# Interleaved score rows, and a new order around the attention projection

**Profile.** The page is one execution under the profiler, slowest core; times in us unless marked ns, Lnnn a source line. Parts: engine busy times, 40 slices in busy tenths (PEclk is TensorE's granted clock), DMA queues, the critical chain, the costliest instruction groups (busy, mean ns, idle before and its releaser), DMA issues.

```text
span 570.1 us, 16742 instructions
## 1 busy us (share of the span) xinstructions
PE 521.4 (91%) x4700; PEld 334.7 (59%) x4700; DVE 421.2 (74%) x1116; ACT 359.2 (63%) x786; POOL 388.0 (68%) x852
## 2 busy tenths in 40 slices
PE   3999997617999999999999999999999999999995
PEld 2555454304666666666666666666666666666663
DVE  6789995424777887787777878777777887787852
ACT  1667675304766676776666767776666777766662
POOL 1667785603777777777777777777777777777763
PEclk9999998756999999999999999999999999999999
DMA  7599899993979898989797988989798989893211
GB/s 225 174 257 297 291 249 233 206 169 58 132 112 135 119 144 111 140 115 147 122 147 112 127 126 114 138 106 140 117 144 111 141 106 144 138 148 67 60 32 37
DMA packets 144898, 81.09 MB, mean 142 GB/s; under 512 B 101818, under 2 KB 130272, under 8 KB 144864
## 3 DMA queue, kind: packets, MB, share of 16 engines
q1 hardware_dynamic: 144864, 80.69, 86.1%
HBM read 56.12 MB, written 23.76 MB: 140 GB/s over the span
## 4 chain that ended last, share of the span: by engine, by line
PE 66%; issue 10%; ACT 8%; POOL 5%; DMA 4%; SPq 4%; DVE 2%; ACTq 0%; POOLq 0%; DVEq 0%
PE qbank L588 13%; PE pvbank L521 11%; PE qbank L570 8%; PE bank L485 8%; PE pvbank L529 7%; PE bank L504 7%; PE bank L510 4%; ACT onT L679 4%; PE qbank L415 3%; PE qbank L556 3%; POOL qp L834 2%; DMA qin<-q_scratch 2%; ACT pm L647 2%; POOL rs L825 1%; SPq L316 1%
## 5 line engine op out<-in xcount | busy, mean ns | idle before, releaser
L771 DVE TENSOR_REDUCE mx<-bank 128x3 f32<-128x432 f32 (+1 forms) x384 | 199.6, 547 | 54.9 <-PE bank L485 54.5
L647 ACT ACTIVATE pm<-bank 128x512 f32<-128x512 f32 x256 | 153.6, 600 | 25.4 <-PE bank L504 19.5
L485 PE MATMUL bank<-kg,qs 113*128 113x144 bf16 x1024 | 121.8, 231 | 6.3 <-DVE mx L771 3.5
L485 PEld LDWEIGHTS bank<-kg,qs 113*128 113x128 bf16 x1024 | 79.6, 99 | 44.8 <-issue 25.2
L663 ACT COPY x2T<-qbank 128x256 f32<-128x256 f32 x64 | 23.8, 372 | 111.8 <-PE qbank L556 111.8
L504 PE MATMUL bank<-qs,kg 116*128 116x256 bf16 x512 | 78.3, 274 | 13.9 <-DMA qs<-mt 13.8
L778 DVE STREAM_TRANSPOSE ot<-pvbank 128x512 f32<-128x512 f32 x64 | 45.9, 717 | 45.8 <-PE pvbank L529 45.8
L588 PE MATMUL qbank<-wf,onT 128*128 128x256 f32 x256 | 72.4, 405 | 7.6 <-ACT onT L679 1.9
L861 POOL TENSOR_TENSOR mp<-mx,zero 128x16 bf16<-128x16 f32 x64 | 14.1, 220 | 89.7 <-DVE mx L771 89.7
L521 PE MATMUL pvbank<-pm,vm 128*32 128x256 f32 x1024 | 69.3, 389 | 1.4 <-issue 1.4
L570 PE MATMUL qbank<-wcen,x2T 128*128 128x256 f32 x256 | 69.3, 393 | 0.9 <-ACT x2T L663 0.9
(11 more groups left out here) (76 smaller groups left out, 798.7 us busy)
## 6 DMA issues: line engine op xcount, KB each, us to landing
qin<-q_scratch SPq DMA_DIRECT2D x96, 256.0 KB, 6.2
q_scratch<-qp SPq DMA_DIRECT2D x16, 768.0 KB
vm<-v_scratch SPq DMA_DIRECT2D x64, 144.0 KB, 4.4
xt<-in_x SPq DMA_DIRECT2D x16, 512.0 KB, 5.1
xr<-in_x SPq DMA_DIRECT2D x32, 256.0 KB, 6.3
out_y<-ob SPq DMA_DIRECT2D x32, 256.0 KB, 3.6
kt<-k_scratch SPq DMA_DIRECT2D x96, 24.0 KB
k_scratch<-kp SPq DMA_DIRECT2D x16, 96.0 KB
```

Of the source, the lines that this page charges most:

```text
L485: mm = pe.matmul(tile[:, (i - first) * GWIN:(i - first + 1) * GWIN], qs[0:KMASK, u % RING, g, 8 * hp:8 * hp + 8].rearrange("k h q -> k (h ...
L647: act.activation(pm[:, par, 2 * j:2 * j + 2].rearrange("p g c -> p (g c)"), tile[:, :], ACT.Exp, scale=SCALE).then_inc(s_ex, 1)
L771: dve.tensor_reduce(mx[:, u % 2, first:past], sbank[j % 2][:, 0:(past - first) * GWIN].rearrange("p (k c) -> p k c", c=GWIN), AX.X, ALU.ma ...
```

**Old kernel.**

- median of 3 runs: 572.37 us
- profiled execution: 571.9 us, span 570.1 us
- granted TensorE clock, mean: 0.968
- busy TensorE, VectorE, GpSimd, ScalarE: 521.4, 421.2, 388.0, 359.2 us
- TensorE busy from 200 to 300 us, from 300 to 400 us: 98.05, 97.97 us
- the same, from 105 to 130 us (seam of the phases): 6.57 us
- projection after attention (L588), share of the chain of waits, 300 to 360 us: 17.0%
- last norm's matmul (L570), the same: 13.8%, 0.92 us each time
- onT copy (L679), the same: 5.0%

**Reference program.**

```python
n1 = layernorm(x)                       # no affine part, eps 1e-5
q = (n1 @ Wq.T).reshape(b, t, 16, 16); k = n1 @ Wk.T; v = n1 @ Wv.T
logits = einsum('btnh,bsh->bnts', q, k) / 4
probs = softmax(where(abs(t - s) <= 64, logits, -1e30))
x = x + einsum('bnts,bsh->btnh', probs, v).reshape(b, t, 256) @ Wf.T + bf
h = layernorm(x)
y = x + h @ W.T + b + h @ (up_aux @ (lora_up @ (lora_down @ down_aux))).T
```

**Change tried.** The 96 rows are ordered (d, copy) instead of (copy, d), in the loads of queries and of keys alike. The loads of the first two tiles are spread over other steps of phase 1. On VectorE the normalisation comes right after the transposed output, before the row maxima of the step. On TensorE the transposes of the normalised output follow the last norm's matmul, and the projection goes between the fourth and fifth group of scores, into columns 256 to 511 of the first half of `pvbank` instead of into `dbank`; VectorE adds x to it ahead of the last two maxima. The values matmuls wait for that addition. On ScalarE the onT copy comes ahead of the last norm's scaling, and the copy into `qs` comes behind the last exponential, `ex(4)`, instead of ahead of it.

```diff
@@ -168,6 +168,7 @@
         qbank = ctx.enter_context(nc.psum_tensor("qbank", [P, FC, 512], F32))
         pvbank = ctx.enter_context(nc.psum_tensor("pvbank", [P, 2, 512], F32))
         wbank = pvbank[:, 0]
+        wfbank = pvbank[:, 0, 256:512]
         sbank, tbank, trbank, dbank = bank[0:2], bank[2:4], qbank[:, 0], qbank[:, 1]
 
         s_early = sem("s_early")
@@ -302,8 +303,8 @@
 
 
 
-            Q_ROWS = ((0, 0), (HD, 0), (2 * HD, 0), (3 * HD, 1), (4 * HD, 1), (5 * HD, 2))
-            K_ROWS = ((0, 0), (HD, 1), (2 * HD, 2), (3 * HD, 1), (4 * HD, 2), (5 * HD, 2))
+            Q_PART = (0, 0, 0, 1, 1, 2)
+            K_PART = (0, 1, 2, 1, 2, 2)
 
             def q_load(t, par, first, past):
 
@@ -312,9 +313,10 @@
 
                         wait(sp, s_qs, BPT * (t - 1))
                         wait(sp, s_qin, 16 * Q_DMAS * t)
-                    for row, part in Q_ROWS[first:past]:
+                    for copy in range(first, past):
+                        part = Q_PART[copy]
                         sp.dma_start(
-                            qin[row:row + HD, par].rearrange("d (h c) t -> d h (c t)", c=FC).bitcast(BF16),
+                            qin[copy:KROWS:Q_DMAS, par].rearrange("d (h c) t -> d h (c t)", c=FC).bitcast(BF16),
                             q_scr[bass.ds(t, 1), :, part * FC:(part + 1) * FC].rearrange(
                                 "o (d h) c t -> d (o h) (c t)", d=HD)).then_inc(s_qin, 16)
 
@@ -324,8 +326,8 @@
                     at = key_block(t * BPT)
 
                     wait(sp, s_kc, BPT * (t - 1) + 1)
-                    for row, part in K_ROWS:
-                        sp.dma_start(kt[row:row + HD, par].bitcast(BF16).rearrange("d (j t) -> d j t", t=P),
+                    for copy, part in enumerate(K_PART):
+                        sp.dma_start(kt[copy:KROWS:Q_DMAS, par].bitcast(BF16).rearrange("d (j t) -> d j t", t=P),
                                      k_scr[0:HD, bass.ds(at, TJ + 2), part]).then_inc(s_k, 16)
                     sp.dma_start(kt[KROWS:KEDGE, par].bitcast(BF16), edge_row[:, bass.ds(at * P, KT)]
                                  ).then_inc(s_k, 16)
@@ -373,11 +375,14 @@
                     sp.wait_ge(s_halo, 16 * 4)
                     for i in range(3):
                         sp.wait_ge(s_stq[i], 16 * S_DMAS)
-                t = (s - 10) // 3
-                if 10 <= s < 16:
-                    q_load(t, t, (s - 10) % 3 * 2, (s - 10) % 3 * 2 + 2)
-                if s in (12, 14):
-                    k_load(t, t)
+                if s in (10, 11):
+                    q_load(0, 0, s - 10, s - 9)
+                elif s in (12, 13):
+                    q_load(0, 0, 2 * (s - 11), 2 * (s - 10))
+                elif s in (14, 15):
+                    q_load(1, 1, 2 * (s - 14), 2 * (s - 13))
+                if s == 13:
+                    k_load(0, 0)
 
             for s in range(-2, TILES):
                 p1(s, s % SLOTS)
@@ -388,8 +393,10 @@
                         sp.dma_start(dst, src).then_inc(s_mask, 16)
                 first_tiles(s)
             loads(0, 0)
+            q_load(1, 1, 4, Q_DMAS)
             for i in range(2):
                 sp.wait_ge(s_stv[i], 16)
+            k_load(1, 1)
             loads(1, 1)
             p1(TILES, 0)
             sp.wait_ge(s_mask, 16 * len(masks))
@@ -515,6 +522,9 @@
                 wait(pe, s_v[u % RING], 16 * (n // RING + 1))
                 for a in range(2):
                     wait(pe, s_ot, n)
+                    if a == 0:
+
+                        wait(pe, s_x2, n)
                     wait(pe, s_ex, STU * n + 2 * (a + 1))
                     for k in range(HG):
                         g = HG * a + k
@@ -566,12 +576,10 @@
                                  idb[:]).then_inc(s_mtp, 1)
                 if there(e, BLOCKS):
                     wait(pe, s_x2T, e + 1)
+                    wait(pe, s_yl, e)
                     for k in range(FC):
                         mm = pe.matmul(dbank[:, 0:WIDTH], x2T[:, k], wcen[:, k], start=(k == 0), stop=(k == FC - 1))
                     mm.then_inc(s_ffn, 1)
-                s(2)
-                st(2)
-                st(3)
                 if there(b, BLOCKS):
                     wait(pe, s_on, b + 1)
                     wait(pe, s_mt, seen(b + 3))
@@ -579,14 +587,18 @@
                     for k in range(FC):
                         mm = pe.transpose(trbank[:, k * P:(k + 1) * P], on[:, k], idf[:])
                     mm.then_inc(s_ntp, 1)
+                s(2)
+                st(2)
+                st(3)
                 s(3)
-                s(4)
                 if there(b, BLOCKS):
                     wait(pe, s_onT, b + 1)
-                    wait(pe, s_yl, b)
+                    wait(pe, s_x2, b)
                     for k in range(FC):
-                        mm = pe.matmul(dbank[:, 0:WIDTH], onT[:, k], wf[:, k], start=(k == 0), stop=(k == FC - 1))
+                        mm = pe.matmul(wfbank, onT[:, k], wf[:, k], start=(k == 0),
+                                       stop=(k == FC - 1))
                     mm.then_inc(s_wf, 1)
+                s(4)
                 s(5)
                 st(4)
 
@@ -667,23 +679,23 @@
                     wait(act, s_m[(u - 3) % RING], 16 * ((m - 2) // RING + 1))
                     act.copy(mt[:, (u - 1) % 2], trbank[0:PARTS * UNITS, 0:P // 2].bitcast(BF16)).then_inc(s_mt, 1)
                 ex(1)
+                if there(b, BLOCKS):
+                    wait(act, s_ntp, b + 1)
+                    wait(act, s_wf, b)
+                    act.copy(onT[:].rearrange("p h (g q) -> p g h q", q=GQ),
+                             trbank[:, 0:WIDTH].rearrange("p (g h q) -> p g h q", h=2, q=GQ)).then_inc(s_onT, 1)
                 if there(e, BLOCKS):
                     wait(act, s_ffn, e + 1)
                     wait(act, s_rs2, e + 1)
                     wait(act, s_ob, e - 1)
                     act.mul(yl[:, u % 2], dbank[:, 0:WIDTH], rs2[:, u % 2:u % 2 + 1]).then_inc(s_yl, 1)
                 ex(2)
-                if there(b, BLOCKS):
-                    wait(act, s_ntp, b + 1)
-                    wait(act, s_wf, b)
-                    act.copy(onT[:].rearrange("p h (g q) -> p g h q", q=GQ),
-                             trbank[:, 0:WIDTH].rearrange("p (g h q) -> p g h q", h=2, q=GQ)).then_inc(s_onT, 1)
                 ex(3)
+                ex(4)
                 if there(a, BLOCKS):
                     wait(act, s_qin, 16 * Q_DMAS * (a // BPT + 1))
                     wait(act, s_stp, STU * (a - 3))
                     act.copy(qs[0:KROWS, ua % RING], q_rows(ua % BPT, ua // BPT % 2)).then_inc(s_qs, 1)
-                ex(4)
 
             def hand_over(n):
                 if n == 0:
@@ -776,8 +788,6 @@
                     wait(dve, s_pv, 2 * (b + 1))
                     wait(dve, s_on, b)
                     dve.transpose(ot[:].rearrange("p a h c -> p (a h c)"), pvbank[:, :, 0:256]).then_inc(s_ot, 1)
-                mx_(0)
-                mx_(1)
                 if there(b, BLOCKS):
                     wait(dve, s_ot, b + 1)
                     dve.reciprocal(rden[:], ot[:, :, :, HD]).then_inc(s_rd, 1)
@@ -787,16 +797,19 @@
                                       ot[:, :, :, 0:HD].rearrange("p a h d -> p (a h) d"),
                                       rden[:].rearrange("p a h -> p (a h)").unsqueeze(2).to_broadcast([P, HEADS, HD]),
                                       ALU.mult).then_inc(s_on, 1)
+                mx_(0)
+                mx_(1)
                 mx_(2)
                 mx_(3)
-                mx_(4)
-                mx_(5)
                 if there(b, BLOCKS):
                     wait(dve, s_wf, b + 1)
                     wait(dve, s_xb, b + 1)
                     wait(dve, s_xtp, b - 1)
                     wait(dve, s_x2b, b - 1)
-                    dve.tensor_tensor(x2[:, pb], dbank[:, 0:WIDTH], xr[:, (u - 3) % XRING], ALU.add).then_inc(s_x2, 1)
+                    dve.tensor_tensor(x2[:, pb], wfbank, xr[:, (u - 3) % XRING], ALU.add).then_inc(s_x2, 1)
+                mx_(4)
+                mx_(5)
+                if there(b, BLOCKS):
                     wait(dve, s_x2, b + 1)
                     dve.bn_stats(st2[:], x2[:, pb]).then_inc(s_st2, 1)
                     wait(dve, s_st2, b + 1)
```

**Effect.** The edit cost 12.5% of the run time.

The kernel after takes 644.45 us (median of 4 runs, 642.89 to 645.29), the kernel before 572.37 us: a ratio of 1.1253, 95% interval 1.1212 to 1.1294. The change makes it 12.5% slower, 72 us.

A forecast was written before the change was run, and what follows sets the result against it. TensorE was taken to set the 6.65 us step; the loop's 1.5 us less the reordering's 0.2 to 0.3 leaves 1.2 to 1.4 us over 61 steps, 73 to 85 us slower, seam plus or minus 5: 652 us, range 636 to 670.

The forecast's parts named there:

- 9.6 us in 55 steps: Head of each step, before the values matmuls: TensorE already waits there for the qs copy, 9.6 us in all.
- The size of the loop: Last transposed scores, last exponential (0.38 us), qs copy (1.05), restart (0.05), with no TensorE work under them: about 1.5 us a step.
- The gain of the reordering: Around the projection on TensorE: it no longer waits for the onT copy, saving 0.2 to 0.3 us a step.
- The prediction's other side: If TensorE had work covering exponential and copy: only 61 times 0.25 us gained, near 557 us; faster by over 1% got 0.04.
- the seam: Between the phases: (d, copy) rows change only the partitions written, first tile's keys load a step later; plus or minus 5 us.
- The slack for the x addition: VectorE's x addition must now end before the next values matmul; claimed to have slack, no size given.

**Why the prediction was right.**

**The main cause.** The prediction of 652 us (636 to 670) rested on one move in the diff that the title of the change doesn't name: ScalarE's copy of the next block's score rows put behind the last exponential. It was said that this closes a loop with no TensorE work under it: the last transposed scores, the last exponential, the copy, and then the values matmuls of the next step, since TensorE's wait for the copy stands ahead of them. That is the cause of the 72 us. TensorE waits for that copy 88.5 us in 61 steps after. With nothing changed but the place of that wait, behind the values matmuls, the kernel takes 562.25 us instead of 644.45; with only the copy moved behind the last exponential in the kernel before, that one goes from 571.57 to 678.38 us (one run). The prediction also read 9.6 us in 55 steps as TensorE already waiting for the copy. These were weight loads, held while the last scores still ran; the matmuls had no such wait, and the copy ended at 324.31, 0.16 us ahead of the last scores' end.

**The size of the loop.** It was put at about 1.5 us a step, by adding the exponential (0.38), the copy (1.05) and their starts. The copy's move alone, in the kernel before, lengthens a step from 6.64 to 8.16 us, 1.52 us. In the kernel before with the copy moved, and in the kernel after alike, the gap itself is 1.42 us: the copy starts 0.28 us after the exponential starts, before the exponential has ended. The other 0.1 us is the values matmuls, which take 1.07 us in the chain behind the gap and took 0.96 us before.

**The gain of the reordering** was put at 0.2 to 0.3 us a step, from the projection that no longer waits for the onT copy. Beside the loop it is that: 8.16 us a step in the kernel before with the copy moved, 7.90 us with the whole change, 0.26 us. The projection takes 0.91 us in the chain (1.13 us before). But this gain holds only next to the loss. With the loop opened (TensorE's wait for the copy moved behind the values matmuls), a step is 6.61 us, 0.03 us under the kernel before; the values matmuls then start 0.13 us after the last scores, with TensorE idle, and take 0.11 us longer in the chain. The prediction's other side, near 557 us without the loop, counted 0.25 us a step; this kernel takes 562 us, and all but some 2 us of its 9 us (61 steps of 0.03) come from the seam of the phases.

**The slack for the x addition** was claimed, and the forecast did not suffer by it: the waits for it are 0.8 us in the whole run of the kernel after. But it was the copy that made the slack, as there the addition ends 1.54 us ahead of the values matmuls. With the loop opened there is none: in all 63 steps with such a start they come 0.24 to 0.29 us after the addition ends, whether it ends ahead of the last scores or behind them, where in the kernel before they started ahead of its end, mostly by 0.45 us. So this new wait most likely takes back what the reordering gains. That is read from the trace; no run takes the wait away.

**The seam was mis-sized.** Plus or minus 5 us was given to the rows and the first loads, as if they changed only which partitions are written. After, phase 2's first transposed scores start 7.5 us earlier, at 123.41 instead of 130.90. They wait for a small transfer of maxima (`qs<-mt`) behind the tile loads: the queue took 3.52 us to issue it, at 124.02, and now 0.86 us, at 120.94. TensorE's wait for it falls from 13.8 to 8.0 us. The new rows and first loads, put alone into the kernel before, give 5.4 us of start and 4.9 us of time (566.65 us against 571.57); where the other 2 us of the start come from isn't shown.

So the measured time lies 7.6 us under the predicted one, most of it the seam: 61 times 1.26 us is 76.9 us, inside the predicted 73 to 85 us.

**What to carry to other kernels.**

A copy that prepares the next step is priced by what it stands behind, not by its length: behind the last instruction that waits for the engine that it feeds, it is a loop of full length, 1.4 us a step here. Where two engines wait for each other, write the loop out, from TensorE's last matmul of a step to its first of the next, and look for what is left to run meanwhile. The cheaper repair may be on the other side: moving the wait behind 1.7 us of matmuls that don't need the data was worth 82 us, moving the copy back 61 us. A long wait can also hide a shorter one: with TensorE's wait for the copy out of the way, the x addition most likely sets when the values matmuls start, and only 0.03 us of the 0.26 us that the new order gained beside the loop is left.

**What the runs showed of the hardware.**

The place of the rows among the partitions changes what DMA work costs, with the same bytes and packets (80.69 MB, 144864). Share times span, the packets took 86.1% of 570.1 us = 491 us before, and 72.4% of 676.5 us = 490 us in the kernel before with the copy moved behind the last exponential; with the (d, copy) rows it was 52.5% of 642.4 us = 337 us after, and 59.0% of 565.0 us = 333 us in the kernel before with the new rows and first loads alone. So it isn't the pace; the new rows and first loads take a third less. From 200 to 500 us, where no first load runs and a step is 6.64 us in both, the DMA share is 0.96 before and 0.59 with the new rows and first loads alone, so the rows do it. A query load of 256 KB lands in 4.0 us (median) instead of 6.2 us; the loads of x, whose place did not change, also land sooner, in 4.0 us instead of 6.3. The Trainium skill's page "SBUF — State Buffer", section "Door 1: The DMA port swizzle", says that DMA bandwidth depends on how many of SBUF's 16 ports the partitions reach; by its formula, worked out here, 16 adjacent rows reach 4 ports, and every sixth row 13. The traces agree in direction; no run here changes the ports and nothing else. In phase 2 the emptier engines bought no time, as the step stayed at 6.64 us.

The kernel before with the copy moved behind the last exponential (one run) stands idle on TensorE for 1.42 us in each step of 8.16 us, and in ten steps TensorE's clock fell: the mean granted clock of these steps is 0.82 to 0.84, of the others 1.00. In one of them it is 0.88 and 0.69 in two neighbouring stretches of 4 us, so partly at the lower of its two levels (1.2 instead of 2.4 GHz). TensorE had just stood idle from 218.52 to 219.94; the values matmuls behind this gap took 1.88 us instead of 1.07, and the step 9.75 us. The step ahead of it had the same gap, and there the clock stayed at 1.00. The kernel after has the same gaps in a step of 7.90 us, and only one step of 9.73 us (clock 0.87 and 0.70 in two stretches of 4 us, with a wait of 1.81 us for the copy in the first). What makes the difference isn't shown; the clock's part in the result is 2 us.
